# Fourier attention on one core: the order of three tiles in one PSUM slot, and which limb DVE multiplies first

**Profile.** The page is one execution under the profiler, slowest core; times in us unless marked ns, Lnnn a source line. Parts: engine busy times, 40 slices in busy tenths (PEclk is TensorE's granted clock), DMA queues, the critical chain, the costliest instruction groups (busy, mean ns, idle before and its releaser), DMA issues. The chain is left out here.

```text
span 7520.7 us, 98927 instructions
## 1 busy us (share of the span) xinstructions
PE 5556.8 (74%) x25873; PEld 2344.8 (31%) x25873; DVE 5993.3 (80%) x6424; ACT 4372.4 (58%) x5647; POOL 4668.3 (62%) x2209
## 2 busy tenths in 40 slices
PE   1102028888888888888888888888888888886877
PEld 1101013333333333333333333333333333332555
DVE  4234139999999999989999999999899999996444
ACT  3224126667666676666666666676666666664111
POOL 1122137777777787777777777777777777774000
PEclk6555569999999999999999999999999999997666
DMA  6776755555555555555555555555555555554010
GB/s 147 176 190 164 207 160 152 157 160 165 164 158 158 157 161 160 158 156 163 160 162 164 166 163 164 158 166 161 160 160 160 159 158 162 163 160 132 20 29 22
DMA packets 303806, 1140.45 MB, mean 152 GB/s; under 512 B 36941, under 2 KB 67892, under 8 KB 288756
## 3 DMA queue, kind: packets, MB, share of 16 engines
q1 hardware_dynamic: 303220, 1133.75, 51.4%
HBM read 797.41 MB, written 343.39 MB: 152 GB/s over the span
## 5 line engine op out<-in xcount | busy, mean ns | idle before, releaser
L757 PE MATMUL f_slots<-f_wq,f_wk 108*128 108x384 f16 x13828 | 3108.9, 337 | 575.7 <-DVE f_prod L983 244.3
L983 DVE SCALAR_TENSOR_TENSOR f_prod<-f_slots,f_prod 128x768 f32<-128x768 f32 x2592 | 2458.9, 949 | 263.9 <-PE f_slots L757 230.4
L983 DVE SCALAR_TENSOR_TENSOR f_expo<-f_slots,f_expo 128x768 f32<-128x768 f32 x2592 | 2455.5, 947 | 138.7 <-PE f_slots L757 67.8
L1017 POOL TENSOR_TENSOR f_expo<-f_expo,f_last 128x768 f32<-128x768 f32 x865 | 1596.3, 1845 | 1237.4 <-ACT f_last L876 1237.4
L757 PEld LDWEIGHTS f_slots<-f_wq,f_wk 108*128 108x128 f16 x13828 | 1075.3, 99 | 2778.6 <-DVE f_expo L983 978.5
L1023 POOL TENSOR_TENSOR f_prod<-f_prod,f_expo 128x768 f32<-128x768 f32 x864 | 1826.1, 2114 | 28.3 <-issue 22.4
L876 ACT ACTIVATE f_last<-f_slots 128x768 f32<-128x768 f32 x865 | 699.4, 809 | 811.9 <-PE f_slots L757 811.8
L748 PE MATMUL f_slots<-f_ex 98*128 98x384 f16 x5190 | 1044.9, 339 | 113.1 <-ACT f_last L876 56.4
L869 ACT ACTIVATE f_prod<-f_slots 128x768 f32<-128x768 f32 x865 | 701.8, 811 | 693.5 <-PE f_slots L757 691.2
L883 ACT ACTIVATE f_pow<-f_prod,f_r 128x768 f32<-128x768 f32 x864 | 803.4, 930 | 137.9 <-POOL f_prod L1023 137.9
L774 PE MATMUL f_av_ps<-f_pow,f_vv 128*17 128x384 f32 x3456 | 745.9, 511 | 138.9 <-ACT f_pow L887 137.6
(11 more groups left out here) (131 smaller groups left out, 3125.5 us busy)
## 6 DMA issues: line engine op xcount, KB each, us to landing
f_wq<-s_feat SPq DMA_DIRECT2D x195, 648.0 KB
f_wk<-s_feat SPq DMA_DIRECT2D x195, 648.0 KB
s_feat<-f_part SPq DMA_DIRECT2D x396, 288.0 KB, 5.2
f_uu<-s_qtrig SPq DMA_DIRECT2D x301, 216.0 KB
f_vb<-s_qtrig SPq DMA_DIRECT2D x301, 216.0 KB
f_uu<-s_ktrig SPq DMA_DIRECT2D x297, 216.0 KB
f_vb<-s_ktrig SPq DMA_DIRECT2D x297, 216.0 KB
f_odd<-s_qpows SPq DMA_DIRECT2D x66, 576.0 KB
```

The costliest lines, as they stand in the source:

```text
L757: mm = nc.tensor.matmul(slots[:, slot, k, 0:QC], wk[:, par, pair, kt], wq[:, par, pair, q], start=True, stop=True)
L983: nc.vector.scalar_tensor_tensor(limb, slots[:, CHAIN_SLOTS[c % 2], :, 0:QC], GNORM, limb, ALU.mult, ALU.mult).then_inc(chained, 1)
L1017: nc.gpsimd.tensor_tensor(expo[:, w % RING], expo[:, w % RING], last[:], ALU.mult).then_inc(joined, 1)
```

**Starting point.**

| engine | busy us | share of the span |
|---|---|---|
| PE matmul | 5556.8 | 74% |
| PE weight load | 2344.8 | 31% |
| DVE | 5993.3 | 80% |
| ACT | 4372.4 | 58% |
| POOL | 4668.3 | 62% |

**Computes.**

```
diff  = q[:, :, :, None, :] - k[:, :, None, :, :]
s     = where(|diff| < 1e-8, R, sin(R * diff) / diff)
score = prod(s, axis=-1)            # over the 16 dimensions of a head
a4    = score ** 4
out   = (a4 / (sum(a4) + eps)) @ v
```

**Patch.** The order in the ahead slot becomes exponent, last pair, first pair. PE fills the last pair ahead of c2 and the first pair ahead of c4, and waits for `first_copied` where it waited for `last_copied`, and the other way round. ACT copies the last pair, then writes the high half where there is one, then copies the first pair. DVE's c = 0, 2, 4 go into `expo` and c = 1, 3, 5 into `prod`, so c0 waits for `joined` and c1 for `first_copied`. POOL's and SP's code is unchanged. An unused constant goes.

```diff
@@ PE, step
-                            pe.wait_ge(last_copied, u + 1)
+                            pe.wait_ge(first_copied, u + 1)
                             exponent_fill(ahead)
                             chain_fill(j, w, 0)
                             chain_fill(j, w, 1)
                             if sums:
                                 weigh(j, w - 2)
                             pe.wait_ge(exped, u + 2)
-                            pair_fill(ahead, 0, AHEAD_SLOT).then_inc(first_filled, 1)
+                            pair_fill(ahead, PAIRS - 1, AHEAD_SLOT).then_inc(last_filled, 1)
                             chain_fill(j, w, 2)
                             job_part(j, w, 0)
                             chain_fill(j, w, 3)
-                            pe.wait_ge(first_copied, u + 2)
-                            pair_fill(ahead, PAIRS - 1, AHEAD_SLOT).then_inc(last_filled, 1)
+                            pe.wait_ge(last_copied, u + 2)
+                            pair_fill(ahead, 0, AHEAD_SLOT).then_inc(first_filled, 1)
@@ ACT, step
-                            first_ahead(u + 1, w + 1)
+                            last_ahead(u + 1)
                             if w % EVERY == 1:
                                 split_high(j + 1, w // EVERY)
-                            last_ahead(u + 1)
+                            first_ahead(u + 1, w + 1)
@@ DVE, step
                                 if c == 0:
+                                    dve.wait_ge(joined, u + 1)
+                                elif c == 1:
                                     dve.wait_ge(first_copied, u + 1)
-                                elif c == 1:
-                                    dve.wait_ge(joined, u + 1)
...
-                                limb = (prod, expo)[c % 2][:, w % RING]
+                                limb = (expo, prod)[c % 2][:, w % RING]
```

More of the change, by code:

```diff
@@ L535 @@
 EVENS = {2: (1, 1), 15: (2, 0), 19: (2, 1), 24: (3, 0)}
-EARLY = JPH + 1
 ROUNDS = (2, 1)
@@ L826, in _ @@
                     pe.wait_ge(exped, 1)
+                    pair_fill(0, PAIRS - 1, AHEAD_SLOT).then_inc(last_filled, 1)
+                    pe.wait_ge(last_copied, 1)
                     pair_fill(0, 0, AHEAD_SLOT).then_inc(first_filled, 1)
-                    pe.wait_ge(first_copied, 1)
-                    pair_fill(0, PAIRS - 1, AHEAD_SLOT).then_inc(last_filled, 1)
                     step(0, True)
@@ L908, in _ @@
                     exponent_ahead(0, 0)
+                    last_ahead(0)
                     first_ahead(0, 0)
-                    last_ahead(0)
                     def step(j, first):
```

**Forecast.** DVE, partly standing in L961 behind POOL's join, was taken as the bound. 2.09 us a pair (67 us) plus 40 us of PE's clock, 107 us, off 7538.6 gave 7430 us; own range 7360 to 7490, wide range 7320 to 7530.

**Outcome.** New time over old: 0.9821, so faster.

The kernel after takes 7399.54 us (median of 4 runs, 7396.99 to 7415.85), the kernel before 7539.37 us beside it: a ratio of 0.9821, 95% interval 0.9804 to 0.9838. That is 140 us faster, where 107 us were forecast (7430 us). The profiled execution took 7401.95 us, its span 7400.1 us. Lines from the ACT code on have numbers lower by one: `split_rest` is L960, the join L1016, `complete` L1022, DVE's multiplication L982.

What follows compares the result with a forecast made beforehand.

Steps and rivals of the forecast that it cites:

- Rival (b): POOL's `complete` goes first and L961 stands through it, 3.3 us in six units: 290 us slower, 7830 us; 12 in 100.
- L961 in five units: In units 1, 4, 7, 10 and 13 L961 falls to 1.35 us: 3.21 us a pair gained.
- `even` of step 2: Step 2's join and `even` come 2.0 us sooner, unit 3's c3 wait goes: 1.18 us a pair gained.
- c0 behind the join: DVE's c0 waits for the join, mainly in units 7, 10 and 13: 1.53 us a pair lost, bounds 0.8 and 1.8.
- Unit 16 "POOL sets its time, nothing booked": In unit 16 `even` has pushed the join back and POOL sets its time: no L961 gain, c0's cost swallowed.
- Units 9 to 11: L961 freed in unit 10, less 0.42 us for unit 10's c0 behind the join: 0.50 us gain.
- one lump of 40 us: PE's stretches at 1.2 GHz, 205 us over the loop: a fifth comes back, 40 us, bounds −30 and 100.
- Unit 19: `even` now starts ahead of L961, which ends 0.85 us later; 0.27 us a pair booked as lost.
- Units 22 to 26: Unit 22's L961 gain is waited for at 26, where c0 waits for the join: 0.50 us a pair lost.
- Units 7–8: L961 freed in unit 7, less 0.42 us for unit 7's c0 behind the join: 0.58 us to be won.

Runs made afterwards that it cites:

- experiment 1: The kernel after with DVE's old order of limbs, so only the new order of the copies stays: 7382.82 us, ratio 0.9822.
- experiment 4: The kernel after with `even` of unit 19 done a unit later, in step 20, where there is no `split_rest`: 7409.36 us, ratio 0.9849.
- 3: The kernel after with PE's wait for f_vv moved two units later, to the product that reads it: 7404.71 us, ratio 0.9833.
- 9: The kernel after with two of each head's six loads cut to a stub from the second pair on: 7223.9 us, ratio 0.9584.
- 11: The kernel before with two of each head's six loads cut to a stub from the second pair on: 7444.18 us, ratio 0.9865.

**Why the prediction was right, and where it wasn't.**

The sign and the main mechanism were right: L961 stood still for POOL's join, and the order of the copies alone gives the whole ratio (experiment 1). Rival (b) was the open risk, and its point of decision held: L960 led `complete` by 0.16 to 0.23 us in all 192 executions (0.28 us were expected), where 0.05 us had been enough. Step by step, with the table:

- **L961 in five units**, forecast 3.21 us: 3.23 us in pair 16 and 3.12 us in the mean, 1.35 us in each. Right.
- **`even` of step 2**, forecast 1.18 us: units 3–4 gained 1.17 us, 0.15 of it L961's. The c3 wait went from 1.15 to 0.00 us in the mean, and c0 of unit 4 waits 1.02 us where c1 waited 0.86. Right.
- **c0 behind the join**, forecast 1.53 us. Unit 7 cost 0.1 instead of 0.42 us: with POOL free, `complete` of unit 5 starts 0.37 us ahead of unit 6's c0 (3959.67, c0 at 3960.04), 0.14 us before the change, and the join of unit 7 comes earlier than the row of before said. Unit 10's c0 is idle 0.52 us longer, and c4 and c2 wait 0.36 us less, so the cover was there and larger than the 0.27 us booked. Unit 13 lost 0.56 us at c0 and won 0.12 at c2. Unit 16, booked at nothing, costs as much as 13 (0.71 us of idle time at c0). About 1.1 us together: the size was off, within the bounds. Experiment 1, where c0 doesn't wait for the join, agrees: units 5–6 take 0.35 us less there and units 12–15 0.87 us less.
- **Unit 16 "POOL sets its time, nothing booked".** This step failed. L961 in unit 16 took 3.10 us in the mean, up to 4.32, because `complete` went first in 12 of 32 pairs; with the join early it is 2.03 us and at most 2.14. Unit 17 then has none of its 12 stretches at the lower clock. Units 16–18 gained 1.67 us.
- **Units 9 to 11**, forecast 0.50 us gain, got 1.90. L961 shrank as booked; unit 11 lost all of its 19 stretches at the lower clock, and c0 of unit 12 waits 0.17 us for PE instead of 1.02 (c2 there 0.55 us less, about what units 12–15 gained in all). The clock had been booked as one lump of 40 us, by a fifth, without a place. It is a fifth of 205 us, which put the whole difference between pair 16 and the mean pair (6.4 us) down to the clock, although 0.97 us of that is c0 of unit 8, which waits in the mean pair and not in pair 16. All in all those stretches went from 464 to 399 us in the loop; if PE sets the time in them, half of those 65 us come back at the full clock, some 30 us. That is an estimate, which no run separates from the other gains; by it the lump was not far off, but it stands in units 11 and 17, while new stretches stand in 20, 7 and 25.
- **Unit 19**, forecast a loss of 0.27 us of 0.85: L960 lengthened by the 0.84 us worked out, and units 19–21 lost 0.97. The cover was there: DVE's wait for ACT in unit 20, 0.53 us a pair before, is gone. But c3 to c5 of unit 20 now wait 0.70 us a pair for PE, with 20 stretches at the lower clock that begin there and none before; in experiment 4, where L960 of unit 19 doesn't stand, none begin there. That cost had no place in the sum. `complete` never took the turn ahead of L960. The line of the wait for ACT in the loop before:

```profile
DVE f_ex L953 <- ACT f_ex L846: 17.0, 32, 0.6
```

- **Units 22 to 26**, forecast a loss of 0.50 us, got a gain of 0.85. L961's gain in unit 22 (0.58 us) was said to be waited for at 26. Most of it wasn't: the wait for the join grew from 1.27 (at c1) to 1.56 us (at c0), but c2 and c3 of unit 26 wait 0.64 us less for PE.
- **Units 7–8.** The largest miss, and no step or rival had it: 1.64 us lost where 0.58 were to be won. The earlier trace rows has the wait of `even` for its DMA, and the prediction used it for unit 26; the wait for f_vv at unit 8 (38.4 us) was in the same view and was left out. Any gain in the units before it makes that wait longer. Experiments 1, 3, 9 and 11 show it: with less data the same units gain 0.76 us.

So the forecast came within 31 us because misses of opposite sign cancelled, and that closeness is luck: units 9–18 and 22–26 gave more than booked, the data at unit 8 and the PE waits of unit 20 took some of it back. Of what was to be seen, the 150.6 us at the join are at the upper edge of the stated 100 to 150, in five units a pair; the clock of 0.96 is at the lower edge.

**What to carry to other kernels.**

A busy row can be a wait: compare the shortest duration of an instruction with its mean, and look for another engine's end that lies at a fixed distance from its own. Book such an instruction by the end to which it is tied, not by its start; as long as it starts before that end, an earlier or later start moves nothing behind it. Before summing gains over a pipeline, list every wait for a DMA in the loop, small ones too: each is a place where the gains of all the units ahead of it can be taken back, and it takes a run with fewer bytes, not with another order of transfers, to tell the pace of the data from that of the engines.

**What the runs showed that was not expected.**

- `split_rest` written with one SBUF input still stands until POOL's instruction ends, and then takes 0.61 instead of 1.21 us.
- The one that waited longer doesn't always go next. In two of 32 pairs of the kernel after, unit 25, L960 started while the join ran, 0.76 and 0.80 us ahead of `complete`, and `complete` went first all the same: L960 took 3.81 and 3.82 us and ended 1.22 us behind it. In the eight other pairs in which L960 of that unit started in the join, it went first. In unit 16 of the kernel before `complete` went first in 12 of 32 pairs, 1.12 to 1.27 us behind L961. So the lead that decided rival (b) decides where L961 and `complete` meet with POOL free, and not where both wait for the join. What does decide there wasn't found. Head pair 0 of the kernel before, unit 16, where L961 starts in the join and stands through `complete` as well:

```profile
1190.66 1.84 POOL L1017 TENSOR_TENSOR f_expo<-f_expo,f_last 128x768 f32<-128x768 f32 x1
...
1191.31 4.17 DVE L961 SCALAR_TENSOR_TENSOR f_part<-f_uu,f_part 128x1152 f16<-128x1152 f32 x1
...
1192.43 1.83 POOL L1023 TENSOR_TENSOR f_prod<-f_prod,f_expo 128x768 f32<-128x768 f32 x1
```

- Behind a head load SP stands inside single issues, in pair 17 for up to 7.75 us, and everything in its queue with it. In the 4.5 us ahead of the first long issue, while issues still take about 0.7 us, the DMA share is 0.88 (218 GB/s); in the 21.8 us of the long ones it is only 0.61 (162 GB/s). So full DMA engines don't explain the long issues; the runs leave the reason open.
